# A decoder layer on eight cores: the attention's prologue put in another order, queries first

## The chip, the cores and the metric

One Trainium2 chip, all eight cores. Each core computes 256 of the 2048 tokens (batch 4, 512 tokens each, two cores per batch entry) and there is no exchange between cores. The metric is the time of the slowest core in microseconds of the device.

## The reference

`x` is (4, 512, 512) and `ctx` is (4, 64, 256). One layer, with a layer norm behind each of its parts:

```python
# 1. latent attention, 16 heads, key 128 wide = 64 plain + 64 rotated, value 128
q   = rms_norm(x @ wq_a) @ wq_b            # 512 -> 192 -> 16 x 128
ckv = x @ wkv_a                            # 512 -> 128 (latent) + 64 (rotated key, shared)
kv  = rms_norm(c) @ wkv_b                  # k_nope, v per head
q_pe, k_pe = rope(q_pe), rope(k_pe)
attn = softmax(qs @ ks.T * 128 ** -0.5)
out  = (attn @ v) @ wo
# 2. cross attention to ctx (16 heads of 32, layer norm on q and k)
# 3. feed-forward of 8 experts, 2 of them shared
```

All products are computed in three parts: each operand is a rounded value (`_hi`) and the rest (`_lo`), and TensorE adds up hi x hi, hi x lo and lo x hi.

## The kernel before

Each engine has its own program, written out by hand, and they meet at semaphores, so the order in each program is fixed. For each split value ScalarE (ACT) rounds (`_hi`), and VectorE (DVE) or GpSimd (POOL) subtracts to get the rest (`_lo`). SyncE (SP) issues the transfers. TensorE (PE) issues its products in program order.

**Prologue.** TensorE multiplies the identity matrix with itself (`WARM_UP` = 26) until work is there. The four token tiles of x are turned (`turn_x`, L336), rounded and split. `wa` holds the latent weights of queries (192 columns) and of keys (128 latent + 64 rotated), side by side as 384 columns, and it is loaded and split in two halves of its rows. `project_x(t)` (L346 to L352) makes query and key latents of the core's own tiles 0 and 1 in one go, and the key latents alone of tiles 2 and 3. Squares and roots (`root_mean_squares`, ACT), scaling (`scale`, DVE), turning of the latents (L380, L388) and of the rotated keys (L394), the queries of the first pair of heads (`q_project_first`, L373), its keys (`k_project(0)`, L421) and `seed` (x added to the output banks, L362) follow. The first scores (L441) end it.

**Periods.** Period n turns the probabilities of head n (`turn`, L458), makes the scores of head n + 1, adds head n - 2 to the output (`output`, L493), makes the values of head n - 1 (`values`, L483) and weighs the latents of head n (`weigh`, L472). Heads go in pairs with their weights: `wqk` (queries and keys, 640 columns) and `wvo` (256 columns of value weights and 1024 of output weights), each with two buffers. Queries of a pair are copied (`keep_q`, ACT), swapped by four small transfers (`swap`, SP), rotated on GpSimd in three steps (`turn_q`, L238, L240, L245), rounded (`split_q`, ACT, L679), and GpSimd takes the rest (L250). Periods 2 and 4 also hold the projection of the context to cross keys and values (`project_ctx`, L519); behind it TensorE waits (`after_ctx`) until ScalarE has copied the bank (`kv_kept`, L770), as the next projection writes the same bank.

In period 1 TensorE runs `q_project(2)`, then `values(0)`, `weigh(1)` and `k_project(2)`. ScalarE rounds `wqk` of pair 2 ahead of period 0, of pair 3 in period 0 and of pair 4 in period 1 (L709); GpSimd takes their rests (L1123) in this order: pair 2 ahead of its loop, pair 3 in period 0, pair 4 in period 2. Values of a head are kept in one buffer (`o_hi`, `o_lo`), so `keep_values(n)` waits for the output of head n - 1 (`y_done`). At the end TensorE issues one tile of the output of head 14, the values of head 15, the other tile, and the output of head 15.

Of the kernel before, what the change touches and what calls it, by code (L numbers as in the profile page):

```python
# [28 lines left out]
AW = QR + KVR + ROPE  # L29
PAIRS = H // 2  # L30
# [12 lines left out]
WARM_UP = 26  # L43
# [74 lines left out]
def attention_phase(nc, kept, dram):  # L118
# [7 lines left out]
    with ExitStack() as ctx:  # L126
        m = Memory(nc, ctx)

        wa_hi, wa_lo = [part[:, :, :].rearrange("p d n -> p (d n)")[:, 0:DT * AW].rearrange("p (d n) -> p d n", d=DT)
                        for part in (xwq_hi, xwq_lo)]  # L130
# [48 lines left out]
        o_hi, o_lo = m.split("o", [P, NQ])  # L179
# [11 lines left out]
        wa_raw = qc  # L191
# [9 lines left out]
        XB, QC, LB = [Y[0], Y[1], QK, M], [S[0], S[1], TR[0], TR[1]], [QK, M, TR[0], TR[1]]  # L201

        Q0 = [S[1][:, 0:NQ], M[:, 0:NQ]]
        v_in = v_wide[:, :, :, :].rearrange("p d j q -> p (d j q)"), x1[:, :, :].rearrange("p t d -> p (t d)")
        v_in = [part.rearrange("p (k n) -> p k n", k=CT) for part in v_in]
        q_first = probs[:, 1, :].rearrange("p (a q) -> p a q", a=2)

        def q_bank(j):
# [6 lines left out]
            "wa_loaded", "small_loaded", "tab_loaded", "x_loaded0", "x_loaded1", "x_loaded2", "wqk_loaded0", "wqk_loaded1",  # L215
# [40 lines left out]
        def _(sp):  # L256
# [6 lines left out]
            def load_vo(j):  # L263
                if j >= 2:
                    sp.wait_ge(s["wvo_lo_kept"], j - 1)
                sp.dma_start(wvo_raw[:, j % 2, :], dram["wvo"][j]).then_inc(s[f"wvo_loaded{j % 2}"], 16)
# [16 lines left out]
            def copy_rotated_keys():  # L283

                sp.wait_ge(s["abT_hi_kept"], 5)
                sp.wait_ge(s["abT_lo_kept"], 5)
# [4 lines left out]
            wa = dram["wa"].rearrange("(k p) n -> p k n", p=P)  # L291
# [8 lines left out]
            sp.dma_start(norm_w[:, :], dram["norm_w"]).then_inc(s["small_loaded"], 16)  # L300
            load_qk(1)
            sp.dma_start(ktab[:, :, :, :], dram["rope_tok"]).then_inc(s["small_loaded"], 16)
# [9 lines left out]
            load_qk(3)  # L312
            for g in range(2):
                sp.dma_start(v_in[g], wkv[:, :, 2 + g, :]).then_inc(s["v_loaded"], 16)
# [17 lines left out]
        def _(pe):  # L332
            def turn_x(t):
                pe.wait_ge(s[f"x_loaded{min(t, 2)}"], 16 if t < 2 else 32)
# [4 lines left out]
            def project_x(t):  # L339

                o = 0 if t < QT else QR
                tokens = slice(t * P, (t + 1) * P)
                pe.wait_ge(s["xT_hi_kept"], t + 1)
                pe.wait_ge(s["wa_hi_kept"], 2)
                for d in range(DT):
                    pe.matmul(QC[t][:, o:AW], xT_hi[:, d, tokens], wa_hi[:, d, o:AW], start=d == 0, stop=False)  # L346
                pe.wait_ge(s["wa_lo_kept"], 2)
                for d in range(DT):
                    pe.matmul(QC[t][:, o:AW], xT_hi[:, d, tokens], wa_lo[:, d, o:AW], start=False, stop=False)
                pe.wait_ge(s["xT_lo_kept"], t + 1)  # L350
                for d in range(DT):
                    mm = pe.matmul(QC[t][:, o:AW], xT_lo[:, d, tokens], wa_hi[:, d, o:AW], start=False,  # L352
                                   stop=d == DT - 1)
                mm.then_inc(s["qc_done"], 1)

            def seed(u):

                pe.wait_ge(s["set"], 5)
                pe.wait_ge(s["xT_lo_kept"], TT)
                for d in range(DT):  # L360
# [3 lines left out]
                mm.then_inc(s["seeded"], 1)  # L364

            def q_project_first(e):

                o, r = e * DK, (2 + e) * DK
# [7 lines left out]
            def turn_query_latents():  # L376
                pe.wait_ge(s["scaled"], 2 * QT)
                pe.wait_ge(s["xT_lo_kept"], TT)
                for t in range(QT):
                    pe.transpose(LB[0][:, t * P:(t + 1) * P], qc[:, t, 0:P], ident[:, :])  # L380
                for t in range(QT):
                    mm = pe.transpose(LB[1][0:QR2, t * P:(t + 1) * P], qc[:, t, P:QR], ident[:, :])
                mm.then_inc(s["abT_done"], 1)

            def turn_key_latents():
                pe.wait_ge(s["scaled"], QT + TT)
                for t in range(TT):
                    mm = pe.transpose(LB[2][:, t * P:(t + 1) * P], qc[:, t, QR:QR + KVR], ident[:, :])  # L388
                mm.then_inc(s["abT_done"], 1)

            def turn_rotated_keys():
                pe.wait_ge(s["k_rot"], 1)
                for t in range(TT):
                    mm = pe.transpose(LB[3][:, t * P:(t + 1) * P], kpe[:, t, :], ident[:, :])  # L394
# [16 lines left out]

            def k_project(j):
# [3 lines left out]
                elif j:  # L416
# [7 lines left out]
            def scores(n, t):  # L424
# [7 lines left out]
                if n < 2 and t == 0:  # L432
                    pe.wait_ge(s["abT_lo_kept"], 4 + n)
# [10 lines left out]
            def turn(n, t):  # L444
# [6 lines left out]
                else:  # L451

                    pe.wait_ge(s["abT_lo_kept"], 5)
# [7 lines left out]
            def weigh(n):  # L461
# [4 lines left out]
                else:  # L466
                    pe.wait_ge(s["ctx_kept"], 1)
                    pe.wait_ge(s["c_split"], 2)
# [6 lines left out]
            def values(n):  # L475
                j, o = n // 2, n % 2 * VD
                pe.wait_ge(s["wvo_lo_kept"], j + 1)
# [8 lines left out]
            def output(n, tiles=tuple(range(QT))):  # L486
                j, o = n // 2, 2 * VD + n % 2 * D
                pe.wait_ge(s["o_lo_kept"], n + 1)
                for t in tiles:
                    for i, (lhsT, rhs) in enumerate(three(  # L490
                            (o_hi[:, t * P:(t + 1) * P], o_lo[:, t * P:(t + 1) * P]),
# [4 lines left out]
            def turn_ctx():  # L496

                pe.wait_ge(s["context_loaded"], 64)
                pe.wait_ge(s["first_kept"], 1)
# [37 lines left out]
            def period(n):  # L537
# [6 lines left out]
                if n == 1:  # L544
                    q_project(2)
# [6 lines left out]
                after_ctx(n)  # L552
                if n and n % 2 == 0 and n // 2 + 2 < PAIRS:
# [1623 lines left out]
```

## Time and profile before

| | us |
|---|---|
| median of 3 runs (lowest, highest) | 272.31 (271.79, 273.34) |
| the profiled execution, its own time | 269.7 |
| its span on the slowest core, 6 | 267.9 |
| spans of cores 0 to 7 | 265.7, 265.4, 264.9, 267.6, 264.9, 266.4, 267.9, 264.9 |
| granted clock of cores 0 to 7 | 0.996, 0.994, 0.996, 0.977, 0.994, 0.985, 0.981, 0.995 |

| engine, core 6 | busy us | share of the span |
|---|---|---|
| TensorE | 245.1 | 91% |
| VectorE | 195.8 | 73% |
| ScalarE | 161.3 | 60% |
| GpSimd | 151.7 | 57% |

The span is the time from the first to the last instruction. The granted clock is the share of full TensorE clock that the core had, 1.0 being 2.4 GHz and 0.5 being 1.2 GHz. The attention takes the first 160 us or so of the span.

### The profile page before, as it was taken

To read this page: it belongs to the slowest core of one execution; us is meant where nothing else is said; L and a number is where in the kernel's file an instruction comes from. 1 tells how busy PE (TensorE), PEld (TensorE's weight loads), DVE (VectorE), ACT (ScalarE), POOL (GpSimd) and SP (SyncE) were. 2 spreads that over 40 slices of the span, in tenths; PEclk is the share of its full clock that TensorE was granted. 3 is DMA by queue.
4 is the path that set the end of the run, shared out by engine and by line. 5 is a ranking of instruction groups with operands and counts; after the bars stand their busy time and mean duration, and the time that the engine had idled before them with its cause. 6 is when DMAs were issued, how large, how long until landed. Compare 5 with 4: busy or idle time off the path is not lost. (4 is left out here: it accounts for less than half of the span.)

```text
span 267.9 us, 4361 instructions; the slowest of 8 cores (264.9 to 267.9 us)
## 1 busy us (share of the span) xinstructions
PE 245.1 (91%) x1499; PEld 207.2 (77%) x1499; DVE 195.8 (73%) x389; ACT 161.3 (60%) x317; POOL 151.7 (57%) x123
## 2 busy tenths in 40 slices
PE   7898777999998999999999979889899999999991
PEld 7796555768686787878888758666679999999991
DVE  0568766667829989898999555796656998785744
ACT  3388676765855968777877542655675733533432
POOL 3046569349439195887678556047414699853320
PEclk9999797999999999999999999999999999999997
DMA  4999441123105430211200316800058367252002
GB/s 119 298 309 266 164 99 51 52 115 104 66 5 150 170 112 7 58 63 38 83 0 1 87 72 168 313 2 0 0 180 247 91 221 235 81 157 78 5 0 78
DMA packets 15634, 29.10 MB, mean 109 GB/s; under 512 B 2582, under 2 KB 5206, under 8 KB 15612
## 3 DMA queue, kind: packets, MB, share of 16 engines
q1 hardware_dynamic: 15532, 28.69, 34.4%
q8 instruction: 12, 0.20, 0.3%
q0 software_dynamic: 80, 0.13, 0.2%
q14 instruction: 10, 0.08, 0.1%
HBM read 26.85 MB, written 0.52 MB: 102 GB/s over the span
## 5 line engine op out<-in xcount | busy, mean ns | idle before, releaser
L1627 POOL TENSOR_TENSOR gu_lo<-gu_raw,gu_hi 128x512 fp32r<-128x512 f32 (+1 forms) x24 | 31.3, 1330 | 5.8 <-ACT gu_hi L1616 5.8
L1128 POOL TENSOR_TENSOR wvo_lo<-wvo_raw,wvo_hi 128x1280 fp32r<-128x1280 f32 x8 | 23.6, 2946 | 18.0 <-ACT wvo_hi L702 18.0
L713 ACT ACTIVATE X<-X,neg_max 128x512 f32<-128x512 f32 x32 | 21.1, 660 | 12.6 <-DVE neg_max L937 11.6
L1749 PE MATMUL GU<-xT_hi,gu_hi 128*128 128x256 f32 x112 | 28.2, 284 | 0.0
L1749 PE MATMUL GU<-xT_hi,gu_lo 128*128 128x256 f32 x112 | 28.0, 282 | 0.0
L954 DVE TENSOR_TENSOR pT_lo<-TR,pT_hi 128x512 fp32r<-128x512 f32 x32 | 21.9, 685 | 5.5 <-ACT pT_hi L720 5.2
L949 DVE TENSOR_SCALAR probs<-X,inv 128x512 f32<-128x512 f32 x32 | 24.0, 751 | 1.1
L937 DVE TENSOR_REDUCE neg_max<-X 128x1 f32<-128x512 f32 x32 | 21.8, 681 | 2.0 <-PE X L441 2.0
L458 PE MATMUL TR<-ident,probs 128*128 128x128 f32 x128 | 19.9, 279 | 2.4 <-DVE probs L949 1.2
L1749 PEld LDWEIGHTS GU<-xT_hi,gu_hi 128*128 128x128 f32 x112 | 21.4, 191 | 0.7 <-ACT xT_hi L93 0.4
L1749 PEld LDWEIGHTS GU<-xT_hi,gu_lo 128*128 128x128 f32 x112 | 21.4, 191 | 0.3
L2017 POOL TENSOR_TENSOR fh_lo<-h,fh_hi 128x256 fp32r<-128x256 f32 x12 | 9.8, 816 | 20.3 <-DVE fh_hi L1901 20.3
L720 ACT ACTIVATE pT_hi<-TR 128x512 fp32r<-128x512 f32 x32 | 18.5, 595 | 4.1 <-PE TR L458 3.8
L472 PE MATMUL M<-pT_hi,c_hi 128*128 128x256 f32 x64 | 18.9, 295 | 1.8 <-DVE pT_lo L954 1.8
L1844 ACT ACTIVATE silu<-GU,bias 128x256 f32<-128x256 f32 x16 | 7.5, 473 | 21.5 <-PE GU L1749 21.5
L1123 POOL TENSOR_TENSOR wqk_lo<-wqk_raw,wqk_hi 128x640 fp32r<-128x640 f32 x8 | 12.5, 1565 | 13.2 <-ACT wqk_hi L709 13.2
L458 PEld LDWEIGHTS TR<-ident,probs 128*128 128x128 f32 x128 | 15.5, 143 | 5.7 <-issue 1.9
L441 PE MATMUL X<-k_hi,q_hi 128*128 128x512 f32 x32 | 16.0, 501 | 2.6 <-DVE q_lo L897 1.7
L472 PE MATMUL M<-pT_hi,c_lo 128*128 128x256 f32 x64 | 18.1, 282 | 0.0
L472 PE MATMUL M<-pT_lo,c_hi 128*128 128x256 f32 x64 | 18.1, 282 | 0.0
L1749 PE MATMUL GU<-xT_lo,gu_hi 128*128 128x256 f32 x112 | 18.0, 283 | 0.0
L250 POOL TENSOR_TENSOR q_lo<-q_rot,q_hi 128x512 fp32r<-128x512 f32 x7 | 9.2, 1318 | 11.9 <-ACT q_hi L679 11.8
(388 smaller groups left out, 787.9 us busy)
## 6 DMA issues: line engine op xcount, KB each, us to landing
gu_raw<-in_wgu_dram SPq DMA_DIRECT2D x6, 1024.0 KB, 6.3
wvo_raw<-in_wvo_dram SPq DMA_DIRECT2D x8, 640.0 KB, 4.2
dn_raw<-in_wdn_dram SPq DMA_DIRECT2D x6, 512.0 KB, 6.2
wqk_raw<-in_wqk_dram SPq DMA_DIRECT2D x8, 320.0 KB, 7.1
stage<-in_xwkv_dram SPq DMA_DIRECT2D x1, 1024.0 KB, 10.3
stage<-in_xwq_dram SPq DMA_DIRECT2D x1, 1024.0 KB, 8.0
stage<-in_xwo_dram SPq DMA_DIRECT2D x1, 1024.0 KB, 5.1
gu_raw<-in_wsu_dram SPq DMA_DIRECT2D x2, 512.0 KB, 3.7
```

Of the source, the lines that this page charges most:

```text
L441: mm = pe.matmul(S[t][:, :], lhsT, rhs, start=i == 0, stop=i == 2)
L458: mm = pe.transpose(TR[t][:, k * P:(k + 1) * P], probs[:, t, k * P:(k + 1) * P], ident[:, :])
L472: mm = pe.matmul(latent, lhsT, rhs, start=k == 0 and i == 0, stop=k == TT - 1 and i == 2)
L713: act.activation(S[t][:, :], S[t][:, :], ACT.Exp, bias=neg_max[:, n % 2, t:t + 1], scale=1.0, accum_out=total[:, n % 2, t:t + 1]).then_inc ...
L720: act.activation(pT_hi[:, :, t * P:(t + 1) * P], TR[t][:, :].rearrange("p (k q) -> p k q", k=TT), ACT.Copy).then_inc(s["pT_hi_kept"], 1)
L937: dve.tensor_reduce(neg_max[:, n % 2, t:t + 1], S[t][:, :], AX.X, ALU.max, negate=True)\
L949: dve.tensor_scalar(probs[:, t, :], S[t][:, :], inv[:, n % 2, t:t + 1], None, ALU.mult)\
L954: dve.tensor_tensor(pT_lo[:, :, t * P:(t + 1) * P], TR[t][:, :].rearrange("p (k q) -> p k q", k=TT), f32(pT_hi[:, :, t * P:(t + 1) * P]), ...
L1123: pool.tensor_tensor(wqk_lo[:, j % 2, :], wqk_raw[:, j % 2, :], f32(wqk_hi[:, j % 2, :]), ALU.subtract)\
L1128: pool.tensor_tensor(wvo_lo[:, j % 2, :], wvo_raw[:, j % 2, :], f32(wvo_hi[:, j % 2, :]), ALU.subtract)\
L1627: op = pool.tensor_tensor(gu_lo[:, k % 2, d, 0:width(k)], gu_raw[:, k % 2, d, 0:width(k)], f32(gu_hi[:, k % 2, d, 0:width(k)]), ALU.subtract)
L1749: mm = pe.matmul(GU[k % 2 * HT + a][:, u * NQ:(u + 1) * NQ], lhsT, rhs, start=i == 0, stop=i == len(steps) - 1)
```

## The change

- `wa` is loaded, split and kept as two parts, the query weights and the key weights, in buffers of their own. Transfers go: query part, x tile 0, x tile 1, key part, x tiles 2 and 3. The rows of biases are loaded from ScalarE's queue instead of SP's, and ScalarE and VectorE handle them ahead of the first x tile. The warm-up has 16 products instead of 26.
- `project(u, t, bank)` makes query latents of tiles 0 and 1, then key latents of tiles 0 to 3. Squares, roots and scaling of keys go by pairs of tiles, and so do the turning of the latents, the first key projection and, on GpSimd, the rotation of keys and the rest of the latents.
- `q_project(1)` stands ahead of the first scores, most of `seed` behind them. `q_project(2)` stands behind `values(0)`.
- On ScalarE the rounding of `wvo` of pair 0 and of `wqk` of pair 2 moves to period 1, of `wqk` of pair 3 behind the key copies of pair 2 in period 1, of `wqk` of pair 4 to period 2. On GpSimd pair 2 moves into period 0, between two parts of `wvo`; pair 3 keeps its place.
- GpSimd takes the rest of `wvo` in two parts (256 and 1024 columns); values wait for the first, outputs for the second.
- `o_hi` and `o_lo` have two buffers, and `keep_values(n)` waits for the output of head n - 2.

```diff
-WARM_UP = 26
+WARM_UP = 16
...
-        o_hi, o_lo = m.split("o", [P, NQ])
+        o_hi, o_lo = m.split("o", [P, 2, NQ])
...
-            sp.dma_start(wa_raw[:, 0:DT // 2, :], wa[:, 0:DT // 2, :]).then_inc(s["wa_loaded"], 16)
-            sp.dma_start(wa_raw[:, DT // 2:, :], wa[:, DT // 2:, :]).then_inc(s["wa_more_loaded"], 16)
+            sp.dma_start(wa_raw[0], dram["wa"][0]).then_inc(s["wa_loaded"], 16)
             load_x(0, slice(0, 1))
             load_x(1, slice(1, 2))
-            sp.wait_ge(s["rows_set"], 1)
-            sp.dma_start(rows_raw[0:BIASES, :], dram["xrows"]).then_inc(s["x_loaded2"], 16)
+            sp.dma_start(wa_raw[1], dram["wa"][1]).then_inc(s["wa_more_loaded"], 16)
             load_x(2, slice(2, TT))
...
 # TensorE, period n
-                if n == 1:
-                    q_project(2)
                 if n in KV_PERIODS:
                     project_ctx(KV_PERIODS.index(n))
                 if n >= 2:
                     output(n - 2)
                 if n:
                     values(n - 1)
                 after_ctx(n)
+                if n == 1:
+                    q_project(2)
...
 # TensorE, prologue
             turn_x(0)
             turn_x(1)
-            project_x(0)
+            project(0, 0, QB[0])
+            project(0, 1, QB[1])
             turn_x(2)
             turn_x(3)
-            for t in range(1, TT):
-                project_x(t)
+            project(1, 0, KB[0])
             turn_query_latents()
-            seed(0)
-            turn_key_latents()
-            pe.wait_ge(s["abT_lo_kept"], 2)
-            pe.wait_ge(s["wqk_lo_kept"], 1)
+            project(1, 1, KB[1])
+            project(1, 2, KB[2])
             q_project_first(0)
-            pe.wait_ge(s["abT_lo_kept"], 3)
-            k_project(0)
+            turn_key_latents(0)
+            project(1, 3, KB[3])
+            k_project_first(0)
+            q_project_first(1)
+            turn_key_latents(1)
             turn_rotated_keys()
-            q_project_first(1)
-            seed(1)
+            seed(0, range(0, 2))
+            k_project_first(1)
+            q_project(1)
             for t in range(QT):
                 scores(0, t)
-            q_project(1)
+            seed(0, range(2, DT))
+            seed(1, range(DT))
             turn_ctx()
...
 # ScalarE
             def keep_values(n):
                 act.wait_ge(s["o_done"], n + 1)
-                if n:
-                    act.wait_ge(s["y_done"], QT * n)
-                act.activation(o_hi[:, :], value, ACT.Copy).then_inc(s["o_hi_kept"], 1)
+                if n > 1:
+                    act.wait_ge(s["y_done"], QT * (n - 1))
+                act.activation(o_hi[:, n % 2, :], value, ACT.Copy).then_inc(s["o_hi_kept"], 1)
 
             def first_period():
 
                 keep_turned(0, 0)
+                keep_ctx()
+                keep_turned(0, 1)
+                softmax(1, 0)
                 keep_k(1)
-                keep_turned(0, 1)
-                act.wait_ge(s["seeded"], QT)
-                split_vo(0, 0)
-                softmax(1, 0)
+                softmax(1, 1)
                 split_q(1)
-                split_vo(0, 1)
-                softmax(1, 1)
                 keep_latent(0)
-                split_qk(3)
...
                 keep_turned(n, 0)
+                if n == 1:
+                    act.wait_ge(s["seeded"], QT)
+                    split_vo(0, 0)
...
                     softmax(n + 1, 0)
                 if n == 1:
-                    keep_q(2)
+                    split_qk(2)
...
                     softmax(n + 1, 1)
+                if n == 1:
+                    split_vo(0, 1)
+                    keep_q(2)
...
                     keep_k(2)
-                if n % 2 == 1 and j + 2 < PAIRS:
+                    split_qk(3)
+                if n == 2:
+                    split_qk(4)
+                if n > 1 and n % 2 == 1 and j + 2 < PAIRS:
                     split_qk(j + 2)
...
 # GpSimd, period n
-                if n % 2 == 0:
+                if n == 0:
+                    split_vo(0, (0,))
+                    split_qk(2)
+                    split_vo(0, (1,))
+                elif n % 2 == 0:
                     split_vo(j)
                 if n % 2 == 0 and j + 3 < PAIRS:
                     split_qk(j + 3)
```

## Rows read from the trace of the kernel before

**Rows 1.** The spans of the cores: us from first to last instruction, mean granted clock.

```profile
core 0: 265.7 us, clock 0.996
...
core 3: 267.6 us, clock 0.977
core 4: 264.9 us, clock 0.994
...
core 6: 267.9 us, clock 0.981
```

**Rows 2.** The waits of TensorE up to 62 us: total us, times, longest us.

```profile
PE X L441 <- DVE q_lo L897: 1.7, 1, 1.7
```

**Rows 3.** Timeline of TensorE, core 4: start us, us, what, [idle before <-releaser].

```profile
28.01 0.50 PE L441 MATMUL X<-k_hi,q_hi 128*128 128x512 f32 x1 [1.68 <-DVE q_lo L897]
...
41.31 0.50 PE L441 MATMUL X<-k_hi,q_hi 128*128 128x512 f32 x1 [0.81 <-POOL q_lo L250]
...
43.24 0.28 PE L409 MATMUL QK<-qaT_hi,wqk_hi 128*128 128x256 f32 x1
...
46.98 0.40 PE L421 MATMUL QK<-cT_hi,wqk_hi 128*128 128x512 f32 x1
...
55.74 0.28 PE L409 MATMUL QK<-qaT_hi,wqk_hi 128*128 128x256 f32 x1
...
59.13 0.60 PE L458 MATMUL TR<-ident,probs 128*128 128x128 f32 x4
```

**Rows 4.** Timeline of TensorE, core 6.

```profile
9.38 0.66 PE L336 MATMUL Y<-ident,stage 128*128 128x128 f32 x4
11.10 0.66 PE L336 MATMUL Y<-ident,stage 128*128 128x128 f32 x4 [1.06 <-DMA stage<-in_x_dram]
...
13.71 0.60 PE L336 MATMUL QK<-ident,stage 128*128 128x128 f32 x4
...
16.70 0.59 PE L346 MATMUL TR<-xwq_hi,wvo_hi 128*128 128x192 f32 x4
...
62.05 0.60 PE L458 MATMUL TR<-ident,probs 128*128 128x128 f32 x4
```

**Rows 5.** Busy time by stretch, core 3: length, PE, PEld, DVE, ACT, POOL, clock, DMA.

```profile
32.00:36.00 4.00, 3.44 (x14) 2.96 (x14) 2.45 (x6) 2.38 (x9) 1.75 (x2) 0.50 0.05 14
```

**Rows 6.** Timeline of GpSimd, core 4.

```profile
44.12 1.56 POOL L1123 TENSOR_TENSOR wqk_lo<-wqk_raw,wqk_hi 128x640 fp32r<-128x640 f32 x1
45.87 1.30 POOL L238 TENSOR_TENSOR q_cos<-q_raw,tab 128x512 f32<-128x512 f32 x1 [0.19 <-ACT q_raw L651]
...
50.93 1.27 POOL L245 TENSOR_TENSOR q_rot<-q_cos,q_swap 128x512 f32<-128x512 f32 x1
```

**Rows 7.** Timeline of ScalarE, core 4.

```profile
47.88 1.21 ACT L693 ACTIVATE k_hi<-QK 64x512 fp32r<-64x512 f32 x2 [0.22 <-PE QK L421]
49.11 0.74 ACT L709 ACTIVATE wqk_hi<-wqk_raw 128x640 fp32r<-128x640 f32 x1
...
52.77 0.64 ACT L713 ACTIVATE X<-X,neg_max 128x512 f32<-128x512 f32 x1
...
54.21 0.60 ACT L770 ACTIVATE k_sel<-QK 128x512 f32<-128x512 f32 x1 [0.67 <-PE QK L519]
```

**Rows 8.** Timeline of VectorE, core 6.

```profile
26.52 1.44 DVE L897 TENSOR_TENSOR q_lo<-q_rot,q_hi 128x256 fp32r<-128x256 f32 x1
```

**Rows 9.** Timeline of all engines at the end of the attention, core 6.

```profile
149.67 0.39 PE L483 MATMUL TR<-ol_hi,wvo_hi 128*128 128x256 f32 x1 [0.50 <-POOL wvo_lo L1128]
...
150.59 0.83 DVE L983 TENSOR_TENSOR k_sel<-k_sel,k_var 128x512 f32<-128x512 f32 x1
...
153.18 0.29 PE L483 MATMUL TR<-ol_hi,wvo_lo 128*128 128x256 f32 x1
...
154.24 0.38 ACT L734 ACTIVATE o_hi<-TR 128x256 fp32r<-128x256 f32 x1 [2.00 <-PE Y L493]
```

**Rows 10.** DMA issues: KB each, us from issue to landing.

```profile
sel<-in_sel_dram POOLq DMA_DIRECT2D x1, 128.0 KB, 7.7
```

More of the change, by code:

```diff
@@ L29 @@
 AW = QR + KVR + ROPE
+LATENTS = 2
 PAIRS = H // 2
@@ L127, in attention_phase @@
         m = Memory(nc, ctx)
-        wa_hi, wa_lo = [part[:, :, :].rearrange("p d n -> p (d n)")[:, 0:DT * AW].rearrange("p (d n) -> p d n", d=DT)
-                        for part in (xwq_hi, xwq_lo)]
+        wa_hi, wa_lo = [part[:, :, :].rearrange("p d n -> p (d n)")[:, 0:DT * AW]
+                        .rearrange("p (u d n) -> p u d n", u=LATENTS, d=DT) for part in (xwq_hi, xwq_lo)]
         norm_w = m.sb("norm_w", [P, 3])
@@ L410, in q_project, with k_project_first @@
                 mm.then_inc(s["q_done"], 1)
+            def k_project_first(g):
+                pe.wait_ge(s["abT_lo_kept"], 3 + g)
+                o, keys = 4 * DK, slice(g * NQ, (g + 1) * NQ)
+                for i, (lhsT, rhs) in enumerate(three((wqk_hi[:, 0, o:o + DK], wqk_lo[:, 0, o:o + DK]),
+                                                      (cT_hi[:, keys], cT_lo[:, keys]))):
+                    mm = pe.matmul(QK[:, keys], lhsT, rhs, start=i == 0, stop=i == 2)
+                if g:
+                    mm.then_inc(s["k_done"], 1)
             def k_project(j):
@@ L670, in split_wa, with keep_ctx @@
                 act.wait_ge(s["wa_more_loaded" if u else "wa_loaded"], 16)
-                part = slice(u * DT // 2, (u + 1) * DT // 2)
-                act.activation(wa_hi[:, part, :], wa_raw[:, part, :], ACT.Copy).then_inc(s["wa_hi_kept"], 1)
+                act.activation(wa_hi[:, u, :, :], wa_raw[u], ACT.Copy).then_inc(s["wa_hi_kept"], 1)
+            def keep_ctx():
+                act.wait_ge(s["turned_ctx"], 1)
+                act.wait_ge(s["rows_set"], 3)
+                for c in range(2):
+                    for g, (o, e) in enumerate(((0, MAIN), (MAIN, KEYS))):
+                        op = act.activation(ctxT[:, g, :, c * KEYS + o:c * KEYS + e],
+                                            M[:, 0:CT * KEYS].rearrange("p (k n) -> p k n", n=KEYS)[:, :, o:e], ACT.Copy)
+                op.then_inc(s["ctx_kept"], 1)
             def split_q(j):
@@ L814, in _ @@
             split_wa(0)
-            split_wa(1)
+            act.wait_ge(s["centred"], 2)
+            act.activation(rows[:, :], rows_raw[:, :], ACT.Copy).then_inc(s["rows_kept"], 1)
             keep_x(0)
             keep_x(1)
-            root_mean_squares(0)
+            split_wa(1)
+            squares(0, 0)
+            squares(0, 1)
+            roots(0, 0)
             keep_x(2)
@@ L901, in split_wa @@
                 dve.wait_ge(s["wa_hi_kept"], u + 1)
-                part = slice(u * DT // 2, (u + 1) * DT // 2)
-                dve.tensor_tensor(wa_lo[:, part, :], wa_raw[:, part, :], f32(wa_hi[:, part, :]), ALU.subtract)\
+                dve.tensor_tensor(wa_lo[:, u, :, :], wa_raw[u], f32(wa_hi[:, u, :, :]), ALU.subtract)\
                    .then_inc(s["wa_lo_kept"], 1)
             def split_latents(js):
-                parts = ((qaT_lo[:, :], qaT_hi[:, 0, :], LB[0][:, 0:NQ], norm_q[:, 0:1]),
-                         (qaT_hi[QR2:P, 1, :], qaT_hi[0:QR2, 1, :], LB[1][0:QR2, 0:NQ], norm_q[0:QR2, 1:2]),
-                         (cT_lo[:, :], cT_hi[:, :], LB[2][:, :], norm_w[:, 2:3]))
+                parts = [(qaT_lo[:, :], qaT_hi[:, 0, :], LATENT_Q[:, 0:NQ], norm_q[:, 0:1]),
+                         (qaT_hi[QR2:P, 1, :], qaT_hi[0:QR2, 1, :], LATENT_Q[0:QR2, NQ:2 * NQ], norm_q[0:QR2, 1:2])]
+                parts += [(cT_lo[:, keys], cT_hi[:, keys], LATENT_K[:, keys], norm_w[:, 2:3])
+                          for keys in (slice(0, NQ), slice(NQ, T))]
                 for j in js:
@@ L926, in split_k_first, with split_k @@
                                   ALU.subtract).then_inc(s["k_lo_kept"], 1)
-            def split_k(j):
-                for e in range(2):
+            def split_k(j, heads=(0, 1)):
+                for e in heads:
                     r = e * ROPE
@@ L963, in split_values @@
                 dve.wait_ge(s["o_hi_kept"], n + 1)
-                dve.tensor_tensor(o_lo[:, :], value, f32(o_hi[:, :]), ALU.subtract).then_inc(s["o_lo_kept"], 1)
+                dve.tensor_tensor(o_lo[:, n % 2, :], value, f32(o_hi[:, n % 2, :]), ALU.subtract).then_inc(s["o_lo_kept"], 1)
             def period(n):
@@ L2107, in lay_out @@
     out = {}
-    out["wa"] = np.concatenate([a["L0_attn_wq_a"], a["L0_attn_wkv_a"]], axis=1)
+    out["wa"] = np.stack([a[f"L0_attn_{n}"].reshape(DT, P, QR).transpose(1, 0, 2) for n in ("wq_a", "wkv_a")])
     kv = a["L0_attn_wkv_b"].reshape(KVR, PAIRS, 2, NOPE + VD)
```

286 lines of the change are left out of this document (158 added, 128 removed).

## The prediction

> **What bounds the kernel now.** I read the spans and clocks of all cores first: they lie between 264.9 and 267.9 us, and the cores at a granted clock of 0.994 and more end up to 3.0 us before core 6 (0.981), which sets the time [rows 1]. The profiled execution took 269.7 us for its span of 267.9; the median of the timed runs is 272.3, 2.6 above, and I carry differences over to it unchanged. The waits of TensorE come next. From about 48 us on TensorE is nearly gapless, so a gain ahead of that point is kept to the end only as far as the first periods keep it. Its longest wait in the attention is the 1.7 us ahead of the first scores [rows 2]. That is where "queries first" aims.
>
> Then TensorE's timeline of core 4, which holds full clock: first scores 28.01, scores of head 2 41.31, query projection of pair 2 43.24, key projection of pair 2 (I call its start W) 46.98, query projection of pair 3 55.74, turn of head 3 59.13 [rows 3]. On core 6, with the same arrivals, that turn starts at 62.05 [rows 4]: 2.9 us are clock. Cores 3 and 6, and core 5 at 0.985, run at half clock for a while behind the wait ahead of the first scores; core 3 has a stretch of 4 us all at 0.50 [rows 5]. So the time is that of an undisturbed order plus about 3 us for the worst core.
>
> **The front, step by step.** Before, the two x tiles of the first half are turned from 9.38 (right behind the 26 warm-up products) and 11.10 (waits for its transfer), and tiles 2 and 3 from 13.71 [rows 4]. Now 0.38 MB of weights lie ahead of x, then both x tiles, then the other weights. The bytes ahead of tiles 2 and 3 stay the same, so they land as before: after 11.10, the landing before them, and no later than 13.71; I take 13.1. The 10 products left out would end the warm-up at about 6.8, ahead of any x, so that costs nothing in work; it opens small gaps at 6.8, 8.2 and 12.2, and I give them no price as long as the clock holds, since tiles 2 and 3 set the pace. The projections become six of 192 columns, at 0.45 per four products 1.35 each [rows 4], 8.1 in all.
> From 13.1: turns 0.9, three projections 4.05 with the 0.6 of the query latents between, first queries 1.0, which gives 19.7; key latents and the last projection 1.6 give 21.3. Squares, root, table load (1.3, moved behind the last root) and the rounding of the rotated query hold ScalarE until 24.4; key latents, first keys (25.8) and the query projection of pair 1, moved ahead of the scores (1.85), let the first scores start at 27.5, 0.5 earlier. ScalarE still has both queries, a key half and the rotated keys to copy (until 29.4), so the first softmax gains 0.4 only.
> The pair-1 queries gain more: their copy ends at 28.25, the four swap transfers at 32.5, VectorE's and ScalarE's work of head 1 goes on meanwhile; GpSimd's three steps, 1.3 each [rows 6], end at 36.3. Their rounding waits behind the softmax of head 1 until 37.1; it takes 0.6 [rows 7], GpSimd's rest 1.3. Scores of head 2 start at 39.1 instead of 41.3: **gain 2.2**. I allow 1 us either way, being a chain of some 25 links.
>
> In that sum VectorE's rest of the rotated query stands at 0.43. Its row shows 1.44 for 256 columns, on top of a GpSimd subtraction [rows 8]; in the new order GpSimd has no work at that time. The Trainium skill (GPSIMD Engine Reference, Specifications) says that GpSimd shares its SBUF interfaces with VectorE and contends with instructions of two SBUF inputs; the slow row agrees, and by that rule the step would cost 1.0 more wherever the two meet.
>
> **The first new wait.** The rounding of the pair-2 query weights moves from before period 0 to period 1 on ScalarE, behind the softmax of head 2. Scores of head 2 take 0.8, its maximum 0.7, then softmax 0.75 and rounding 0.74 [rows 7], with keep_turned fitting in between, then GpSimd's rest 1.56 [rows 6]: 4.95 after the scores' start, at 44.05. TensorE, done with scores and values, stands at 41.4. It waits 2.6. Behind the wait stand q_project(2), weigh(1) and k_project(2). The row 43.24 to 46.98 holds query projection, values and weigh, 3.74; without values (0.36, now ahead) 3.4 is left [rows 3]. W is 44.05 + 3.4 = 47.4 rather than 46.98: **of the 2.2, nothing is left, and 0.4 is lost**.
>
> **The second new wait.** split_qk(3) on ScalarE moves behind the key copies of pair 2, and GpSimd's split_qk(3) still stands ahead of turn_q(2). From W: key copies 0.9 to 2.1, rounding to 2.9 [rows 7], GpSimd 1.56 to 4.45, the three steps of turn_q to 8.35 [rows 6]. Behind turn_q queue on ScalarE split_q(2) 0.6, softmax 0.8 and the copy of k_sel 0.6 [rows 7], for which TensorE waits before q_project(3): W + 10.3. Before, it started at 55.74 = W + 8.76 [rows 3]. **Cost 1.55.** The turn of head 3 then comes at W + 13.75 = 61.1 for 59.13: 1.95 later on an undisturbed core. What is late next: GpSimd's turn_q(3), about W + 20.5, needed at W + 22; that is covered.
>
> **The rest of the attention.** o in two buffers frees keep_values(n) from y_done of the output just before. But TensorE issues output(n-2) ahead of values(n-1), so the removed wait had ended anyway, in every head but the last. There it counts: values end at 153.5, the copy starts at 154.24 behind half an output [rows 9]; now at 153.5: **gain 0.75**. Value weights in two parts take away the wait of 0.5 for them in period 15, but k_sel is ready only at 151.42 [rows 9], so 0.15 of it stays. Two GpSimd instructions for one cost 0.1 each time, off the path. The later value-weight rounding of pair 0 is covered by the first wait. Moves of seeds, context copies, key halves: they fill gaps, nothing. The wait of SP for wa_lo before the value loads ends at 13 and costs nothing, the loads being needed at 70.
>
> **The sum.** +1.95 - 0.9 = +1.05 undisturbed. Clock: the 1.7 gap goes; gaps of 1.8 (before scores of head 2), 2.6 and 1.55 come, and the last two stand before stretches in which TensorE sets the pace. Bounds: -3.0, no core falls any more (the spread of rows 1); +2.4, one core runs such a stretch at half clock for some 5 us more, which at rows 5's 4 us and more is possible. I take +0.55. Together +1.6: 269.7 becomes 271.3, and 272.3 becomes **273.9 us**.
>
> **Rivals.**
> *The clock holds (the other side).* The gap that precedes the half-clock stretches of three cores is closed. If none falls, the slowest is like core 0, 265.7 [rows 1], +1.05 = 266.75: 1.15 less, 271.2; with the new waits together 0.3 shorter than worked out it is below 270.9, faster. For: the fill is solid from 24.5 to 30.3. Against: longer gaps come. The Trainium skill (TensorE: Matmul & The Clock Gate, What's actually happening) says the clock is set by how busy the engine has been lately; rows 5 agree, and it speaks against this rival wherever a wait opens. Chance 0.28, of it 0.22 faster.
> *Gain and loss cancel.* The front is 1 us faster than my chain and the tail as said: 272.3. Chance 0.08.
> *Half clock in the wrong place.* After the 2.6 wait, in the stretch that sets W: 276.3. Chance 0.13.
> *The rows of biases land late.* They go out on ScalarE's own queue now, and ScalarE copies them ahead of the first x tile, VectorE ahead of the first weights. Up to 7.5 us it is free; landing at 10.9, as sel does (issued 3.14, 7.7 to land [rows 10]), it costs 2 us: 275.9. Against: 12 KB in few pieces. The Trainium skill (DMA: Bandwidth & Descriptors, Queues, rings and completion order) lets each DMA engine take turns between queues, by which they would land early. Chance 0.05.
> My forecast holds 0.46, own range 272.7 to 275.1, of it 0.27 slower and 0.19 same. No change in what is done is a part of the forecast: fourteen of sixteen heads see nothing of the second buffer.
>
> **Numbers.** 0.5% is 1.36 us, about what a measurement tells from none. Faster 0.22; same 0.19 + 0.06 + 0.08 = 0.33; slower 0.27 + 0.13 + 0.05 = 0.45. Range 270.3 (clock holds and the front is 0.9 better) to 276.3.
>
> **What would show it.** First scores near 27.5; scores of head 2 near 39; a wait of q_project(2) for wqk_lo of over 2 us; GpSimd's wqk_lo of pair 3 after the key copies of pair 2 and turn_q(2) behind it; k_sel late, q_project(3) waiting 1.5; o_hi of the last head right behind values; half-clock stretches from 44 on. Wrong: q_project(2) that doesn't wait, or scores of head 2 at 38 or earlier, or all cores at 0.99.

## The result, and the profile after

The changed kernel takes 276.4 us (median of five runs, 275.0 to 277.1); the kernel before took 272.1 us beside it (five runs, 271.8 to 273.3). The ratio is 1.0138, with a 95% interval of 1.0111 to 1.0164. It is slower, and by more than the forecast of 273.9 us: the median lies just past the upper end of the range, 276.3. A program on all eight cores has, in some executions, a second and slower state in which one die ends behind the other; the ratios here leave such executions out, and so need not be the quotient of the medians beside them.

The spans of the cores after, in the form of [rows 1]. Core 0 is near those of before, the slowest is 6.0 us behind the slowest of before:

```profile
core 0: 267.4 us, clock 0.986
...
core 6: 268.6 us, clock 0.974
core 7: 273.9 us, clock 0.956
```

The waits of TensorE after, core 0 (total us, times, longest). In [rows 2] the longest wait in the attention was 1.7 us, ahead of the first scores. Now it is 2.5 us, for the rest of `wqk`:

```profile
PE QK L419 <- POOL wqk_lo L1190: 2.5, 1, 2.5
...
PE X L463 <- POOL q_lo L252: 1.7, 1, 1.7
...
PE QK L419 <- ACT k_sel L813: 1.3, 1, 1.3
PE TR L398 <- DVE qc L927: 1.0, 1, 1.0
...
PE TR L404 <- POOL kpe L1161: 0.5, 1, 0.5
```

TensorE's timeline on core 6, which holds full clock up to 60 us (start, length, what, [idle before <- releaser]): first scores, scores of head 2, query projection of pair 2, key projection of pair 2 (the W of the prediction), query projection of pair 3, turn of head 3. It answers to [rows 3]:

```profile
26.94 0.50 PE L463 MATMUL X<-k_hi,q_hi 128*128 128x512 f32 x1
...
39.19 0.50 PE L463 MATMUL X<-k_hi,q_hi 128*128 128x512 f32 x1 [1.67 <-POOL q_lo L252]
...
44.20 0.39 PE L419 MATMUL QK<-qaT_hi,wqk_hi 128*128 128x256 f32 x1 [2.55 <-POOL wqk_lo L1190]
...
47.69 0.40 PE L441 MATMUL QK<-cT_hi,wqk_hi 128*128 128x512 f32 x1
...
57.88 0.39 PE L419 MATMUL QK<-qaT_hi,wqk_hi 128*128 128x256 f32 x1 [1.26 <-ACT k_sel L813]
...
61.37 0.60 PE L480 MATMUL TR<-ident,probs 128*128 128x128 f32 x4
```

Who feeds these waits: ScalarE and then GpSimd on the same core, the roundings of pair 2 (41.79) and pair 3 (49.82), and GpSimd's rest of each. The turn of pair 2's queries starts at 52.14, right behind the second. They answer to [rows 6, 7]:

```profile
41.79 0.73 ACT L752 ACTIVATE wqk_hi<-wqk_raw 128x640 fp32r<-128x640 f32 x1
...
49.82 0.74 ACT L752 ACTIVATE wqk_hi<-wqk_raw 128x640 fp32r<-128x640 f32 x1
...
57.24 0.58 ACT L813 ACTIVATE k_sel<-QK 128x512 f32<-128x512 f32 x1
```

```profile
42.60 1.54 POOL L1190 TENSOR_TENSOR wqk_lo<-wqk_raw,wqk_hi 128x640 fp32r<-128x640 f32 x1 [2.53 <-ACT wqk_hi L752]
...
50.64 1.55 POOL L1190 TENSOR_TENSOR wqk_lo<-wqk_raw,wqk_hi 128x640 fp32r<-128x640 f32 x1 [4.09 <-ACT wqk_hi L752]
```

The order of the work does what the prediction said. The same program on core 7 shows what it left too small. Its timeline where two more gaps stand, and behind them:

```profile
23.81 0.44 PE L398 MATMUL TR<-ident,qc 128*128 128x128 f32 x2 [1.05 <-DVE qc L927]
24.78 0.79 PE L404 MATMUL TR<-ident,kpe 128*128 128x128 f32 x4 [0.53 <-POOL kpe L1161]
...
26.86 0.41 PE L419 MATMUL TR<-qaT_hi,wqk_hi 128*128 128x256 f32 x1
27.08 0.41 PE L419 MATMUL TR<-qaT_lo,wqk_hi 128*128 128x256 f32 x1
...
30.02 0.79 PE L463 MATMUL X<-k_hi,q_hi 128*128 128x512 f32 x1
```

From 26.86 to 27.08 is 0.22 us for one product of 256 columns; on core 6 such a step is 0.12 (44.42 to 44.54, the two products behind the one at 44.20). The first scores come at 30.02 for 26.94: 3.1 us for the same work. The stretches of core 7 (length, busy PE, granted clock, DMA share, GB/s), with one much later:

```profile
20.00:30.00 10.00, 8.42 (x45) 0.76 0.93 295
30.00:40.00 10.00, 8.38 (x45) 0.90 0.35 85
40.00:50.00 10.00, 5.79 (x35) 0.95 0.10 27
50.00:60.00 10.00, 10.00 (x41) 0.88 0.38 118
220.00:230.00 10.00, 10.00 (x67) 0.84 0.52 161
```

By stretches of 1 us the clock is 1.00 from 24 to 25, 0.58 from 25 to 26 and 0.50 from there to 31: it falls right behind the second of the two gaps. It recovers, and falls again at 49 us, behind the wait of 2.55 us. On core 7 the turn of head 3 starts at 66.55 for 61.37 on core 6: 5.2 us of clock. Six of the eight cores have such a stretch between 20 and 60 us (1, 5 and 7 both times, 2 the first, 3 and 4 the second), where before it was three, the worst of them, core 6, 2.9 us late after two falls, at 28 and at about 42 us [rows 3, 4]. The last line is another matter, which the experiments take up: in this execution every core has a granted clock of 0.81 for a while between 200 and 250 us. It makes about half of the 6.0 us: the turn of the normed rows, the first step of TensorE behind the attention, starts at 161.87 on core 7 for 158.90 on core 6 before.

At the end of the attention the copy of the last head's values (152.18) stands right behind their products, the last of which starts at 151.87, and the last output waits 0.32 us (core 0; it answers to [rows 9]):

```profile
152.18 0.38 ACT L777 ACTIVATE o_hi<-TR 128x256 fp32r<-128x256 f32 x1 [1.52 <-PE TR L505]
...
153.17 0.47 PE L516 MATMUL Y<-wvo_hi,o_hi 128*128 128x512 f32 x1 [0.32 <-DVE o_lo L1019]
```

From the turn of head 3 to the turn of the normed rows it is 95.1 to 95.3 us on the eight cores, for 96.8 to 96.9 before: a gain of 1.66 us (95.2 for 96.85 in the middle).

### The profile page after: what moved, and what is told of

It reads as the page before. It is cut to its first block and busy times, and to the rows that moved or that the text cites. A ratio compares the mean times of both kernels' runs of the same rounds, so it can differ in the third digit from the quotient of the medians.

```text
span 273.9 us, 4410 instructions; the slowest of 8 cores (267.4 to 273.9 us)
## 1 busy us (share of the span) xinstructions
PE 250.8 (92%) x1506; PEld 212.8 (78%) x1506; DVE 193.3 (71%) x389; ACT 161.2 (59%) x318; POOL 152.7 (56%) x135
## 5 line engine op out<-in xcount | busy, mean ns | idle before, releaser
L1197 POOL TENSOR_TENSOR wvo_lo<-wvo_raw,wvo_hi 128x256 fp32r<-128x256 f32 (+1 forms) x16 | 25.0, 1563 | 12.1 <-ACT wvo_hi L745 12.1
L1820 PE MATMUL GU<-xT_hi,gu_hi 128*128 128x256 f32 x112 | 29.5, 294 | 0.0
L1820 PE MATMUL GU<-xT_hi,gu_lo 128*128 128x256 f32 x112 | 29.3, 292 | 0.0
L1820 PEld LDWEIGHTS GU<-xT_hi,gu_hi 128*128 128x128 f32 x112 | 22.8, 204 | 0.7 <-ACT xT_hi L94 0.4
L1820 PEld LDWEIGHTS GU<-xT_hi,gu_lo 128*128 128x128 f32 x112 | 22.9, 204 | 0.3
L494 PE MATMUL M<-pT_hi,c_hi 128*128 128x256 f32 x64 | 19.6, 307 | 1.1 <-DVE pT_lo L1009 1.0
L1190 POOL TENSOR_TENSOR wqk_lo<-wqk_raw,wqk_hi 128x640 fp32r<-128x640 f32 x8 | 12.5, 1561 | 14.4 <-ACT wqk_hi L752 14.4
L1820 PE MATMUL GU<-xT_lo,gu_hi 128*128 128x256 f32 x112 | 18.8, 293 | 0.0
```

The costliest lines, as they stand in the source:

```text
L494: mm = pe.matmul(latent, lhsT, rhs, start=k == 0 and i == 0, stop=k == TT - 1 and i == 2)
L1197: pool.tensor_tensor(wvo_lo[:, j % 2, cols], wvo_raw[:, j % 2, cols], f32(wvo_hi[:, j % 2, cols]), ALU.subtract).then_inc(s["wvo_lo_kept"], 1)
L1820: mm = pe.matmul(GU[k % 2 * HT + a][:, u * NQ:(u + 1) * NQ], lhsT, rhs, start=i == 0, stop=i == len(steps) - 1)
```

## The experiments

The theory: the two late roundings of `wqk` cost the front's gain, and the gaps that the new order opens let the granted clock fall on more cores and for longer; the slowest core sets the time, so this costs far more than the 0.55 us of the forecast. Rivals: the loss is all in the waits; or in the shorter warm-up; or in the stretch of 0.81. Beside these runs the kernel before takes 269.6 to 269.8 us.

**All roundings of `wqk` early again, the rest of the change kept.**

```diff
 # ScalarE
             keep_latents(1)
+            split_qk(2)
             first_period()
 # end of first_period
                 keep_latent(0)
+                split_qk(3)
 # period n: no split_qk(2), (3), (4) of their own
-                if n > 1 and n % 2 == 1 and j + 2 < PAIRS:
+                if n % 2 == 1 and j + 2 < PAIRS:
                     split_qk(j + 2)
 # GpSimd: split_qk(2) ahead of period 0, split_qk(3) between the parts of wvo
```

> The changed kernel with the query and key weights of pairs 2, 3 and 4 rounded and split as early as before, so that neither query projection of pair 2 nor that of pair 3 should wait. Theory of the order (the two new waits are what costs): the waits of 2.5 and 1.3 us on TensorE vanish, head 3 is turned 3.5 to 4 us earlier than in the changed kernel on a core at full clock (about 57.5 for 61.5), and with the shorter gaps fewer cores fall to half clock; time 270 to 272.5, at or below the kernel before. Theory of the clock (the gaps ahead of the scores, at 22 to 25 us, are where the clock is lost): three or four cores still fall at 24 to 34 us, time about 273 to 274. If the 0.81 stretch of the feed-forward part belongs to the chip and not to the order, it is there in this run too.

Measured: 266.5 us, 0.9902 times the kernel before (0.9873 to 0.9931), so 2.4% less than the changed kernel and faster than both. On core 5, query projection of pair 2, W and turn of head 3:

```profile
41.76 0.28 PE L419 MATMUL QK<-qaT_hi,wqk_hi 128*128 128x256 f32 x1
...
45.15 0.40 PE L441 MATMUL QK<-cT_hi,wqk_hi 128*128 128x512 f32 x1
...
57.33 0.60 PE L480 MATMUL TR<-ident,probs 128*128 128x128 f32 x4
```

Core 5 holds full clock up to 60 us. The first wait is gone (the projection starts 2.3 us behind the scores of head 2 for 5.0), and from W to the turn it is 12.2 us for 13.7. The turn of head 3 stands 4.0 us earlier than on core 6 of the changed kernel and 1.8 earlier than on core 4 before [rows 3]. The gap at 22 to 25 us is untouched, and five cores still fall behind it; cores 0 and 7 show 0.76 from 20 to 30 us (spans 264.9 against 261.5 on core 5). A sixth, core 1, falls at about 33 us. The expectation had 270 to 272.5 us and so too little gain: an undisturbed core gains the 4.0 us, and the slowest ones, 0 and 7, have one fall where the slowest had two.

**The back of the change alone, on the kernel before.**

```diff
-        o_hi, o_lo = m.split("o", [P, NQ])
+        o_hi, o_lo = m.split("o", [P, 2, NQ])
...
-            def split_vo(j):
+            def split_vo(j, parts=(0, 1)):   # waits counted for two parts
```

> The kernel before with two buffers of values and the value weights' rest in two parts, and nothing of the new prologue. My forecast put 0.9 us on this part, ahead of the last output. The traces say 1.7: on core 0 the changed kernel is 1.72 us later at the turn of head 3 and 0.06 at the layer norm. If the part gives the whole of that, the span of a core at full clock falls by 1.7, and the time by 1.5 to 1.9; if some of it came only from VectorE catching up behind a late start, the span falls by 0.9 and the waits for pT_lo in the middle of the attention stay as before.

Measured: 268.2 us, 0.9958 (0.9935 to 0.9981). From the turn of head 3 to the turn of the normed rows 95.2 us on seven cores and 95.4 on core 4, for 96.85: a gain of 1.7 where the forecast had 0.9.

**The gaps filled.** The changed kernel with products whose result nobody reads: 7 and 4 of 256 columns ahead of the two groups at 22 to 25 us, 10 of 512 columns ahead of `q_project(2)`.

```diff
+            pe.wait_ge(s["first_q"], 3)
+            for _ in range(7):
+                pe.matmul(M[:, 0:NQ], ident_r[:, :], qaT_hi[:, 0, :], start=True, stop=True)
             turn_key_latents(1)
+            for _ in range(4):
+                pe.matmul(M[:, 0:NQ], ident_r[:, :], qaT_hi[:, 0, :], start=True, stop=True)
             turn_rotated_keys()
...
                 if n == 1:
+                    pe.wait_ge(s["k_lo_kept"], 4)
+                    for _ in range(10):
+                        pe.matmul(QK[:, :], ident_r[:, :], cT_hi[:, :], start=True, stop=True)
                     q_project(2)
```

> The changed kernel with products without use in its gaps: 7 and 4 of 256 columns ahead of the turning of the last latents and of the rotated keys, 10 of 512 columns ahead of the query projection of pair 2. Nothing that it computes changes. Theory of the clock: no core is at half clock between 24 and 55 us, head 3 is turned at about 61.5 on all cores instead of 61.4 to 66.6, and the time falls by 3 to 4 us, to 272.5 to 273.5. Theory of the order alone: the gaps are there because of the waits, the fill changes nothing, 276.

Measured: 269.8 us, 1.0006 (0.9983 to 1.0028). The same waits for other engines are all there, only TensorE is busy in them (core 6):

```profile
22.09 1.09 PE L607 MATMUL M<-qaT_hi,ident_r 128*128 128x256 f32 x7
...
41.95 2.46 PE L577 MATMUL QK<-cT_hi,ident_r 128*128 128x512 f32 x10
44.70 0.39 PE L419 MATMUL QK<-qaT_hi,wqk_hi 128*128 128x256 f32 x1 [0.29 <-POOL wqk_lo L1198]
```

The projection of pair 2 still starts at 44.7 and the turn of head 3 at 61.9, half a microsecond later than on core 6 without the fill, whose first scores were 0.4 earlier too (26.94 for 27.36). But seven cores hold full clock from 20 to 60 us (core 1 falls at about 33), and all spans lie between 265.6 and 266.7. Extra work, no wait less, and the loss is gone: it was clock.

**The warm-up of before in the changed kernel**, `WARM_UP = 26`.

> The changed kernel with 26 products of warm-up instead of 16. If the shorter warm-up costs clock early, fewer cores are at half clock from 24 us on and the time falls by 1 or more. If it doesn't matter, the first x tile is turned when the warm-up ends at about 9.3 instead of 8.5 on most cores, and the first scores come 0 to 0.8 later: 276 to 277.

Measured: 275.1 us, 1.0213 (1.0188 to 1.0238). On core 0 the warm-up now ends at 10.3 us, where the first x tile was turned at 7.7 before that edit, and the last x tile is turned at 14.75 us for 12.37. The gaps of 1.05 and 0.53 us are followed by half clock on six cores, and every core shows it between 20 and 60 us. The shorter warm-up is not the cause of the loss; it is worth about 2 us (1.0213 for 1.0138 and, below, 1.0146).

**The changed kernel again, and one gap at a time.** Three kernels beside each other: the changed kernel itself, then with the fill at 22 to 25 us alone, then with the one ahead of `q_project(2)` alone.

> The changed kernel once more, as the mark for the others of this call. If the half clock after the gaps and the stretches of granted clock 0.81 in the feed-forward part belong to the order of the work, 1.010 to 1.018 times the kernel before, with half-clock stretches on several cores between 20 and 60 us and with 0.81 stretches between 200 and 250 us again. If the 0.81 stretches were the chip's of that moment, none here (the filled kernel had none on any core), and a ratio up to 0.006 lower, since they cost core 0 1.7 us.

Measured: 273.5 us, 1.0146 (1.0095 to 1.0196). Half clock falls again on all eight cores, but the late stretch is gone; core 7 between 220 and 230 us:

```profile
220.00:230.00 10.00, 10.00 (x74) 1.00 0.67 211
```

So the order of the work does not by itself bring the 0.81 stretch: the same kernel ran without it. In the execution where it stood it made core 7 some 3.1 us longer (112.0 us from the turn of the normed rows to the end, for 108.9 before); here it is 108.8 on core 7. The ratio is the same without it, so the stretch is not what makes the kernel slower: here the slowest core reaches the turn of the normed rows at 162.58 us, for 158.90 before.

> The changed kernel with 7 and 4 useless products of 256 columns only in the two gaps at 22 to 25 us. In the trace of the changed kernel cores 1, 5 and 7 fell to the half clock behind these gaps (26.9 for 30.0 us at the first scores) and cores 2, 3, 4 behind the wait for the rest of wqk at 45 us (61.4 for 64 to 65 us at the turn of head 3). If the two gaps act each by itself: no half clock from 24 to 40 us, still half clock between 45 and 60 us on some cores, slowest core like cores 3 and 4: 1 to 2 us less than the changed kernel, about 1.009 times the kernel before. If the first fall alone matters: level with the kernel before.

Measured: 272.4 us, 1.0106 (1.0059 to 1.0154). Core 0:

```profile
32.00:36.00 4.00, 3.87 (x15) 0.63 0.52 125
...
48.00:52.00 4.00, 4.00 (x17) 0.50 0.13 44
```

No core falls before 32 us now, and every core falls at the wait of 2.5 us. Cores 0 and 1 fall at about 33 us as well, behind a wait of 0.97 us for `probs` that is not filled.

> The changed kernel with 10 useless products of 512 columns only ahead of the query projection of pair 2, in the wait for the rest of wqk. If the gaps act each by itself: half clock from 24 to 40 us on some cores (first scores at 30 us), none from 45 to 60 us, the slowest core 1 to 2 us less than in the changed kernel, about 1.008 times the kernel before. If the wait of 2.5 us is the whole cost: level with the kernel before, as with both gaps filled (1.0006).

Measured: 271.4 us, 1.0111 (1.0071 to 1.0152). Up to 60 us core 3 alone falls, at the first gap, and no core falls at the filled one. But then cores 0, 3 and 7 fall, some 2.4 us behind the end of the second new wait, the 1.25 us ahead of `q_project(3)`, which is not filled (with all roundings early, where this wait is gone, no core falls there). Core 3 sets the time (span 269.3), cores 0 and 7 end at 267.4, the five without a fall at 265.5 to 266.4. Core 3, then core 0:

```profile
24.00:28.00 4.00, 3.47 (x17) 0.60 0.99 249
```

```profile
60.00:64.00 4.00, 4.00 (x19) 0.58 0.08 21
```

The traces show that each gap acts by itself: with a gap filled no core falls at it, and the falls at the others go on, with two more places than the theory had, the waits of 0.97 us at 31 and of 1.25 us at 58 us. The ratios show less. Closing one of the two gaps gives back about a quarter of the loss by the ratios (1.0146 to about 1.011), and by the medians 1.1 us of 3.7 with the first filled and 2.0 with the second; the three intervals overlap. One core of eight that falls elsewhere is enough to keep the rest of the loss.

**Early roundings and the first gap filled**: the first experiment and the fill at 22 to 25 us together.

> The changed kernel with the roundings of wqk of pairs 2 to 4 back at their early places (0.990 times the kernel before by itself) and with the useless products in the gaps at 22 to 25 us. In the early version cores 0, 1, 6 and 7 showed the half clock or a granted clock below 1 between 20 and 40 us and had spans of 264.9, 262.4, 263.5 and 264.9 us, against 261.7 and 261.5 us on cores 4 and 5 without. If the gap at 22 to 25 us sets the clock: all cores near 262 us, 0.980 to 0.985 times the kernel before. Rival, the fall comes at random of the gap: ratio 0.990 again.

Measured: 265.0 us, 0.9815 (0.9775 to 0.9856) of the kernel before: the best version of all.

```profile
core 0: 261.7 us, clock 0.998
core 1: 263.1 us, clock 0.990
```

Seven cores hold full clock from 20 to 60 us and end between 261.6 and 262.1 us. One fell (core 1, between 32 and 36 us, behind the wait of 0.97 us). Where five cores fell behind the gaps at 22 to 25 us without the fill, none does.

**Pair 2 early, pairs 3 and 4 late.** The roundings of `wqk` of pair 2 at their early places on ScalarE and GpSimd, nothing else.

> The changed kernel with only the rounding of wqk of pair 2 back at its early place (ScalarE ahead of the first period, GpSimd ahead of period 0); pairs 3 and 4 stay late. If there are two waits, each with its own price: the wait of 2.5 us ahead of the query projection of pair 2 goes, the key projection of pair 2 starts near 45.3 us on an undisturbed core, and the wait ahead of q_project(3) on the copy of k_sel stays, with the turn of head 3 near 59.1 us for 57.6 us in the early version: about 0.995 times the kernel before. If the second wait only follows from the first: the turn of head 3 at 57.6 us and 0.990, as with all pairs early.

Measured: 268.4 us, 0.9980 (0.9945 to 1.0014). The 0.995 of the first theory lies in that interval, the 0.990 of the second does not. The second wait stands alone (core 0; the core's clock was low further ahead, so read the distances):

```profile
48.60 0.40 PE L441 MATMUL QK<-cT_hi,wqk_hi 128*128 128x512 f32 x1
...
58.78 0.39 PE L419 MATMUL QK<-qaT_hi,wqk_hi 128*128 128x256 f32 x1 [1.26 <-ACT k_sel L811]
...
62.28 0.60 PE L480 MATMUL TR<-ident,probs 128*128 128x128 f32 x4
```

From W to the turn of head 3 it is 13.68 us, as in the changed kernel, for 12.15 with all early (core 4): 1.53 us, and not a consequence of the first wait. Cores 1 and 4 fall behind it, at about 58 us.

**The two edits at the back, one by one, on the kernel before.**

> The kernel before with the two buffers of o_hi and o_lo alone, the value weights split in one part. Both together gave 0.9958 and took the span of an undisturbed core from 264.9 to 263.3 us, where my working had 0.75 for the buffers, at the last head, and 0.15 for the parts. If the buffers carry it: from the turn of head 3 to the turn of the normed rows 1.4 to 1.6 us less than before on every core, ratio 0.994 to 0.997. If the 0.75 was right and the parts do the rest: 0.75 us less, 0.996 to 0.998, and the waits of the turns for pT_lo stay as before.

> The kernel before with the rest of the value weights taken in two parts alone, one buffer of o. By the working 0.15 us; a look at the two together has 1.6 us. If the parts carry more than that: up to 0.9 us less between the turn of head 3 and the turn of the normed rows; if not, level with before in every row but the first wait for wvo_lo.

Two buffers of `o` alone: 268.9 us, 0.9985 (0.9958 to 1.0013). Value weights in two parts alone: 268.6 us, 0.9977 (0.9951 to 1.0002). Neither ratio tells it from no change, but the traces do, since from the turn of head 3 to the turn of the normed rows the cores of a run agree within 0.1 (but for core 4 with both, 95.4): 96.1 us with the buffers, 95.9 with the parts, 95.2 with both, 96.85 with none. The waits of TensorE, core 0, first with the buffers, then with the parts:

```profile
PE TR L483 <- DVE pT_lo L954: 1.2, 3, 0.6
...
PE TR L483 <- POOL wvo_lo L1128: 0.5, 1, 0.5
...
PE Y L493 <- DVE o_lo L964: 0.3, 1, 0.3
```

```profile
PE Y L494 <- DVE o_lo L965: 1.1, 1, 1.1
...
PE TR L483 <- DVE pT_lo L955: 0.4, 1, 0.4
```

The buffers take 0.7 us off the wait for `o_lo` (1.0 on core 0 before). The parts take off the 0.5 for `wvo_lo`, and two of three waits for `pT_lo` at the values' product (1.3 in three before, 0.4 in one now). These two did not hang on the rest of `wvo`: the product at 81.89 us waited 0.55 us, and GpSimd's instruction of 1280 columns had ended at 79.07. It was VectorE, as the profile says. Its instruction ahead of `pT_lo` takes 1.77 us in the kernel before and 1.21 with the parts (core 0, first before, then with the parts):

```profile
79.38 1.77 DVE L1026 SCALAR_TENSOR_TENSOR k_sel<-mean,k_sel 128x512 f32<-128x512 f32 x1
```

```profile
78.50 1.21 DVE L1027 SCALAR_TENSOR_TENSOR k_sel<-mean,k_sel 128x512 f32<-128x512 f32 x1
```

The same instruction on `stage`, ahead of the other wait, takes 1.54 us before and 0.95 with the parts (1.19 on core 4 with both edits, the one core with 95.4). GpSimd works beside it in each case, at other moments; why it is shorter there, no run isolates. Of these 1.4 us 0.95 reach the turn of the normed rows; the rest turns up in smaller waits.

**The kernel before with its own gap filled**: 7 products of 512 columns ahead of its first scores.

```diff
             seed(1)
+            for _ in range(7):
+                pe.matmul(S[0][:, :], ident_r[:, :], cT_hi[:, :], start=True, stop=True)
             for t in range(QT):
                 scores(0, t)
```

> The kernel before with 7 useless products of 512 columns in the idle 1.68 us ahead of its first scores. In the kernel before the slowest core ends at 267.9 us and the fastest at 264.9 us (medians over 13 executions). If the clock that falls behind this gap makes that distance: no granted clock under 1 between 28 and 48 us, all cores near 265 us, 0.990 to 0.993 times the kernel before. If the fall comes from something else (the waits at 32 us, or the cold start): the half-clock stretches stay on some cores and the ratio is 1.000.

Measured: 268.9 us, 0.9975 (0.9961 to 0.9989). Neither theory's number. Core 5, timeline and stretches:

```profile
26.73 1.82 PE L583 MATMUL X<-cT_hi,ident_r 128*128 128x512 f32 x7
...
37.53 0.39 PE L472 MATMUL M<-pT_hi,c_hi 128*128 128x256 f32 x1 [1.51 <-DVE pT_lo L956]
...
40.43 0.66 PE L458 MATMUL TR<-ident,probs 128*128 128x128 f32 x4 [1.20 <-DVE probs L951]
41.93 0.59 PE L441 MATMUL X<-k_hi,q_hi 128*128 128x512 f32 x1 [0.84 <-POOL q_lo L250]
```

```profile
28.00:32.00 4.00, 3.96 (x21) 1.00 0.58 202
...
40.00:44.00 4.00, 2.73 (x12) 0.77 0.31 82
```

No core falls at 28 us any more, where three did before [rows 1, 5]. Instead seven of eight fall at 41 to 42 us, behind three waits of 1.51, 1.20 and 0.84 us that stood in the kernel before too, where core 6 fell there a second time. The first theory is right about the place and wrong about the gain: with one gap closed the falls come at the next.

## Why the prediction was wrong in size

- *The front: scores of head 2 at 39.1, gain 2.2.* 39.19 on core 6, but partly by luck, as three errors cancel. Tiles 2 and 3 were turned from 11.67 instead of 13.1, 1.4 earlier. From there to the first scores it took 15.3 us for 14.4, so they came at 26.94, 0.6 earlier than 27.5. From there to the scores of head 2 it took 12.25 for 11.6.
- *The first new wait, 2.6 us, W at 47.4.* Held: 2.55 us, from the scores' start to the projection 5.01 for 4.95, W at 47.69. The terms that the working names add up to 4.55; the other 0.4 it leaves to `keep_turned`, without a row.
- *The second new wait, cost 1.55.* Held: 1.53 by the run with pair 2 early. The turn of head 3 came 2.24 later than on core 4 before, for 1.95.
- *The rest of the attention, 0.9.* Too small: 1.66. The buffers gave the 0.75 of the working; the value weights in parts gave 0.95 by themselves instead of 0.15. The working priced only the wait that names `wvo_lo` [rows 9]; that VectorE's instructions ahead of two waits for `pT_lo` would become 0.56 and 0.59 us shorter stood nowhere in it.
- *The sum of an undisturbed core, +1.05.* Turn of the normed rows 156.58 on core 6 for 156.04 on core 4 before: +0.54. Two errors partly cancel in it, 0.3 too little up to the turn of head 3 and 0.8 too little gain behind it.
- *The clock term, "I take +0.55".* This is the step that failed. When the changed kernel ran again, its slowest core ended at 271.4 and 271.8 us, for a median of 267.9 before. That is +3.7, and with 0.5 for the undisturbed order about 3.2 are left for the clock, past the bound of 2.4 as well. The bound priced one fall of one core, behind the new waits. The first place was not in the sum at all: the gaps of 1.05 and 0.53 us at 22 to 25 us. The working has the key latents waiting for the squares until 24.4 and never asked what TensorE does meanwhile. Cores 1, 5 and 7 fell both there and at the wait of 2.55 us. That the falls would come from 44 us on was right for half of them.

The rival "half clock in the wrong place" put the fall behind the 2.6 us wait and the time at 276.3. It named one of the two places. That the median is 276.4 is no proof of it: cores 3 and 4, which fell there alone, ended at 270.9, and the slowest were those that fell twice. "The clock holds" did not come true, as six of eight cores fell. "Rows of biases late" is refuted by the trace: VectorE starts on them at 5.95 us on core 6, ahead of the 7.5 up to which it is free. The Trainium skill (TensorE: Matmul & The Clock Gate, HAM oscillation — how this bites in real kernels) says that waits for transfers between bursts of products make the clock go down again and again, and names another order of the loop as a remedy. The early roundings (0.990) and the fill (1.0006) agree, and here it is waits of 0.5 to 2.6 us for other engines that came ahead of the falls.

What stays open: why a given core falls and its neighbour, with arrivals within 0.1 us, does not (cores 6 and 4 of the changed kernel: same times up to 44.2, then W at 47.69 and 50.29). Up to 41 us the changed kernel, its second run and the run with the later gap filled do the same work, and there four, seven and one of the cores fell. Open are also why VectorE's instruction is shorter behind the parts, and where the stretch of 0.81 comes from.

## What to carry to other kernels

Price a gap of the engine that sets the pace twice: its length, and the chance that the clock falls behind it, on the slowest of eight cores. List every gap that the new order opens, with those of half a microsecond that stand close together, and ask of each step in which one engine catches up what TensorE does in the meantime. Where a gap can't be closed by order, useless products in it are worth trying (from 1.0146 to 1.0006 here), but in all of the gaps, since the falls then come at the next one left; and a small weight preparation moved late into an empty slot is not free when the engine behind it takes twice as long.

## What the hardware showed that I had not expected

In one execution all eight cores had a granted clock of 0.81, in the midst of work without a gap, for 14 us or more in all between 207 and 248 us (224 to 237 us on cores 0 to 3); in the second profiled execution of the same kernel none had. It cost 1.6 us on core 0 and 3.1 on core 7. A pair of gaps of 1.05 and 0.53 us was followed by half clock on four cores, and 11 useless products in them cost little: with both gaps filled the first scores stand between 26.9 and 27.9 us on all cores, where half clock put them at up to 30.0.
